# Attention scores in four column pieces set between transposes, and weighted values of two key tiles at a time

### What is the reference?

```python
scores = jnp.einsum('bhqd,bhkd->bhqk', query, key_) / jnp.sqrt(jnp.float32(D_K))
scores = scores + rel_bias.transpose(2, 0, 1)[None]
scores = jnp.where(mask, scores, -1000000000.0)
attn = jax.nn.softmax(scores, axis=-1)
x = jnp.einsum('bhqk,bhkd->bhqd', attn, value)
...
x = x + _L0_ffn_ref(_layernorm(x, axis=-1), ...)
```

### What does the change do?

Where there is no mask, the scores of a q tile are made in four matmuls of 256 columns, each just ahead of one of the first four transposes of that q tile, in place of two of 512 ahead of all eight. The semaphore for the scores is raised by the last piece. The weighted values keep their order of key tiles but come in q tiles 0, 2, 4 and 6 only, two key tiles in a row; q tiles 1, 3, 5 and 7 have none. The number of columns that pass through TensorE is the same; the score matmuls and their weight loads double in number.

```diff
--- before.py
+++ after.py
@@ -701,8 +701,8 @@
             k -= T_BANKS
 
 
-    VALUES_NEXT = {t: t - LAG for t in range(LAG, QT)}
-    VALUES_AFTER = {t: QT - LAG + t for t in range(LAG)}
+    VALUES_NEXT = {4: (0, 1), 6: (2, 3)}
+    VALUES_AFTER = {0: (4, 5), 2: (6, 7)}
 
     with ExitStack() as ctx:
         sb = lambda name, shape, dt: ctx.enter_context(nc.sbuf_tensor(name, shape, dt))
@@ -958,10 +958,23 @@
                 if kt == QT - 1:
                     ins.then_inc(values_ready, 1)
 
+            PIECES = 4
+            WIDE = S // PIECES
+
+            def score_piece(p, t, piece, masked):
+                slot = t % 2
+                bank = ps[:, 2 * slot + piece // 2, (piece % 2) * WIDE:(piece % 2 + 1) * WIDE]
+                keys = slice(piece * WIDE, (piece + 1) * WIDE)
+                ins = pe.matmul(bank, q_parts[:, p, t * P:(t + 1) * P], k_parts[:, p, keys],
+                                start=True, stop=not masked)
+                if masked:
+                    ins = pe.matmul(bank, exchange_b[:], penalty[:, slot, keys], start=False, stop=True)
+                if piece == PIECES - 1:
+                    ins.then_inc(scores_ready, 1)
+
             def head(i, p, masked):
                 n = i * 2 + p
                 for t in range(QT):
-                    slot = t % 2
                     if real(n):
                         if t == 0:
                             pe.wait_ge(q_loaded[p], (i + 1) * 2 * DMA)
@@ -970,14 +983,9 @@
                             pe.wait_ge(bias_done, QT * n + t - 1)
                         if masked:
                             pe.wait_ge(penalty_ready, QT * n + t + 1)
-                        for k in range(S // 512):
-                            bank = ps[:, 2 * slot + k]
-                            ins = pe.matmul(bank, q_parts[:, p, t * P:(t + 1) * P],
-                                            k_parts[:, p, k * 512:(k + 1) * 512], start=True, stop=not masked)
-                            if masked:
-                                ins = pe.matmul(bank, exchange_b[:], penalty[:, slot, k * 512:(k + 1) * 512],
-                                                start=False, stop=True)
-                        ins.then_inc(scores_ready, 1)
+                        if masked or t < LAG and not real(n, 1):
+                            for piece in range(PIECES):
+                                score_piece(p, t, piece, masked)
                     for idx in range(first_item[t], PER if t == QT - 1 else first_item[t + 1]):
                         kind, _, h = items[idx]
                         if not item_exists_at(n, idx):
@@ -989,6 +997,8 @@
                                 pe.wait_ge(probs_ready, QT * n + t - LAG + 1)
                             for k in range(4):
                                 kt = 4 * h + k
+                                if h == 0 and real(n) and not masked:
+                                    score_piece(p, t, k, masked)
                                 ins = pe.transpose(bank[:, k * P:(k + 1) * P],
                                                    probs[:, (t - LAG) % 4, kt * P:(kt + 1) * P], exchange[:])
                         elif kind == "sums":
@@ -1003,9 +1013,11 @@
                                                 start=True, stop=True)
                         ins.then_inc(item_ready, 1)
                     if t in VALUES_NEXT and real(n, 1):
-                        weighted_values(i if p == 1 else i - 1, 1 - p, n, VALUES_NEXT[t])
+                        for kt in VALUES_NEXT[t]:
+                            weighted_values(i if p == 1 else i - 1, 1 - p, n, kt)
                     if t in VALUES_AFTER and real(n, 2):
-                        weighted_values(i - 1, p, n, VALUES_AFTER[t])
+                        for kt in VALUES_AFTER[t]:
+                            weighted_values(i - 1, p, n, kt)
 
             with pe.If(all_kept == 1):
                 loops(pe, lambda i, p: head(i, p, False), True)
```

### What did one profiled run look like?

How to read it: one execution, slowest core, us unless ns; L and a number is a source line. 1 busy time by engine, 2 the same in 40 slices (tenths; PEclk the granted TensorE clock), 3 DMA queues, 4 the chain that set the end, 5 groups by cost and what they waited for, 6 DMA issues and landing times. The chain is left out here.

```text
span 2116.7 us, 44956 instructions
## 1 busy us (share of the span) xinstructions
PE 2086.6 (99%) x14482; PEld 1135.1 (54%) x14482; DVE 1495.1 (71%) x2467; ACT 1248.2 (59%) x2199; POOL 257.3 (12%) x547
## 2 busy tenths in 40 slices
PE   8999999999999999999999999799999999999999
PEld 5455546666666666666666666444444444444444
DVE  5655549888888988888898898565454555645442
ACT  4333349988898898888889889433222232323221
POOL 1100001211211121121112112100000000000000
PEclk9999999999999999999999999899999999999999
DMA  7766574333333333433333333354333333434200
GB/s 213 202 170 168 142 219 140 104 102 123 109 103 109 121 105 103 127 103 103 113 119 103 105 124 92 113 188 143 120 124 119 123 130 103 159 106 132 79 20 20
DMA packets 261813, 259.41 MB, mean 123 GB/s; under 512 B 152272, under 2 KB 202576, under 8 KB 261712
## 3 DMA queue, kind: packets, MB, share of 16 engines
q1 hardware_dynamic: 241744, 213.62, 32.8%
q0 software_dynamic: 20032, 45.30, 7.1%
HBM read 216.20 MB, written 42.47 MB: 122 GB/s over the span
## 5 line engine op out<-in xcount | busy, mean ns | idle before, releaser
L879 DVE CUSTOM_DVE_ANT_0 biased<-ps_attend,skew 128x1024 f32<-128x1024 f32 x512 | 626.4, 1224 | 110.1 <-PE ps_attend L975 71.3
L916 ACT ACTIVATE probs<-biased,neg_max 128x1024 f32<-128x1024 f32 x512 | 588.9, 1150 | 110.5 <-DVE neg_max L879 106.0
L992 PEld LDWEIGHTS ps_attend<-exchange,probs 128*128 128x128 f32 x4096 | 479.9, 141 | 103.0 <-ACT probs_T L929 3.6
L992 PE MATMUL ps_attend<-exchange,probs 128*128 128x128 f32 x4096 | 533.2, 273 | 1.2 <-ACT probs_T L929 1.0
L1173 ACT ACTIVATE hidden<-ps_feed,b1T 128x512 f32<-128x512 f32 x128 | 88.0, 687 | 506.3 <-PE ps_feed L1345 506.2
L1345 PE MATMUL ps_feed<-xT,w_cut 128*128 128x512 f16 x1536 | 349.8, 379 | 1.4 <-DVE xT L1235 1.4
L1355 PE MATMUL ps_feed<-w_cut,h_cut 128*128 128x512 f16 x1536 | 350.9, 379 | 0.0
L955 PE MATMUL ps_attend<-probs_T,v_head 128*32 128x256 f32 x4096 | 326.2, 390 | 0.2 <-DVE o_head L868 0.2
L929 ACT COPY probs_T<-ps_attend 128x512 f32<-128x512 f32 x576 | 319.1, 565 | 1.5 <-PE ps_attend L992 1.5
L975 PE MATMUL ps_attend<-k_parts,q_parts 128*128 128x512 f16 x1024 | 311.3, 386 | 4.4 <-issue 3.7
L895 DVE COPY probs_T<-ps_attend 128x512 f32<-128x512 f32 x448 | 304.5, 680 | 2.1 <-PE ps_attend L992 2.1
(11 more groups left out here) (92 smaller groups left out, 1554.2 us busy)
## 6 DMA issues: line engine op xcount, KB each, us to landing
weights_in<-in_w SPq DMA_DIRECT2D x128, 512.0 KB, 4.2
skew<-rel_scratch SPq DMA_DIRECT2D x64, 960.0 KB, 4.8
q_parts<-q_scratch SPq DMA_DIRECT2D x128, 128.0 KB, 2.7
k_parts<-k_scratch SPq DMA_DIRECT2D x128, 128.0 KB, 2.8
c_in<-in_ctx SPq DMA_DIRECT2D x8, 1024.0 KB, 6.5
x_in<-in_x POOLq DMA_DIRECT2D x8, 1024.0 KB, 8.0
k_scratch<-qk_cut SPq DMA_DIRECT2D x32, 256.0 KB, 3.2
v_scratch<-v_out SPq DMA_DIRECT2D x32, 256.0 KB, 4.4
```

Of the source, the lines that this page charges most:

```text
L879: dve.tensor_tensor_reduce(out=biased[:, t % 4], in0=ps[:, 2 * (t % 2):2 * (t % 2) + 2].rearrange("p b k -> p (b k)"), in1=skew[:, p, at:a ...
L916: act.activation(probs[:, unit % 4], biased[:, unit % 4], ACT.Exp, bias=neg_max[:, col:col + 1], scale=-1.0, accum_out=row_sum[:, par, uni ...
L992: ins = pe.transpose(bank[:, k * P:(k + 1) * P], probs[:, (t - LAG) % 4, kt * P:(kt + 1) * P], exchange[:])
```

### What were the times without the change?

| | |
|---|---|
| median of 3 runs | 2119.29 us (2117.79 to 2119.62) |
| profiled execution, its own time | 2118.3 us |
| its span in the trace | 2116.7 us |
| PE busy | 2086.6 us (99%) |
| PE weight loads busy | 1135.1 us (54%) |
| DVE busy | 1495.1 us (71%) |
| ACT busy | 1248.2 us (59%) |

### Did it help?

The edit cost 2.5% of the run time.

The kernel with the change takes 2170.94 us (median; 2170.26 to 2172.42) against 2118.54 us for the kernel before, measured beside it: ratio 1.0246, 95% interval 1.0229 to 1.0262. It is slower by 52 us, where 2083 us was forecast.

The account below looks back on a forecast made before the run. The prediction took TensorE to bound the attention at 16.07 us per head, above a 15 us floor for VectorE and ScalarE. Pairing saves net 0.58 us per head, 37 us over 64 heads, interleaving nothing: 2083 us, range 2048 to 2110.

Parts of the forecast that it names:

- TensorE paces the attention: In the attention, TensorE sets the time: 1.98 us per q tile from scores to scores, 16.07 us per head.
- a floor of 15 us for VectorE and ScalarE: Per head of attention, each is busy 14.4 us; with their handovers the floor was put near 15 us.
- TensorE's own sum: Per head on TensorE: 16.07 us, less 0.96 for four switches there and back, plus about 0.38 for small products standing alone.
- The gain of pairing, 37 us: In the values: fewer switches between transposes and 32-column tiles save net 0.58 us per head, 37 us over 64 heads.
- The interleaving: Score pieces between transposes: likelier no gain; if weight loads hide, up to 4 x 0.05 us a q tile, about 2054 us.
- The way to a slower kernel that was named: Three returns per q tile from transpose to score weights cost 0.10 us each, 2.4 per head, about 2234 us; slower 0.09.

### Why was the prediction wrong?

The main cause of the outcome: setting the score pieces between the transposes delays the last piece of every q tile by three transposes, 0.33 us. VectorE, which starts on a whole q tile when the last piece is done, starts 1.15 us behind the first score column in place of 0.82, the copies that free TensorE's banks come later, and TensorE waits for them. The same order also brings the first transpose 0.33 us closer to the first score column, so that it asks for its bank earlier; this is the smaller part, by the estimate further down. With the same matmuls and the same pairing, but all four pieces ahead of the transposes, the kernel took 2105.2 us; with the pieces between them 2170.9. The place of the pieces is worth 66 us.

- TensorE paces the attention: right for the kernel before (880.00 us busy of 880), and for its time alone. The prediction left a spare of one microsecond between TensorE's 16.07 us per head and a floor of 15 us for VectorE and ScalarE, and used it as if TensorE could not be made to wait above that floor. That floor says what these engines can do when their work is always ready. It says nothing of when it is ready.
- TensorE's own sum: right. Without waits, the steps after make 8 q tiles of 1.315 us, 4 pairs of 1.00 with 0.10 to get there, and 0.25 and 0.31 us for the two small products behind q tiles 3 and 5 that now stand alone: 15.48 us. Forecast was 16.07 - 0.58 = 15.49.
- The gain of pairing, 37 us: the mechanism was right, the size was not. The pairing alone gave 10.5 us, since about 0.45 of the 0.58 us saved per head came back as waits for banks.
- The interleaving was put at nothing, or at a gain of up to 0.2 us a q tile: this is the step that failed. On TensorE it is indeed neutral: steps of 0.11 us, so a transpose's time is not a weight load that could be hidden. But it was costed on TensorE alone. Alone it lost 25.5 us, 0.40 us per head, for it takes slack twice: the scores are done 0.33 us later, so all that follows on VectorE and ScalarE is later, while the first transpose comes 0.33 us earlier behind the first score column (0.11 in place of 0.44) and needs its bank earlier.
- The two parts add up to more than their sum: 10.5 us gained and 25.5 lost alone, 52 lost together. Both draw on one slack. Per head the waits are 0.45 us with the pairing alone, and 1.40 with both: 0.64 ahead of the scores of q tile 4, 0.15 ahead of those of q tile 6, 0.39 and 0.22 within the transposes of q tiles 6 and 2. 15.48 + 1.40 is 16.88 us; measured are 16.92 from one head to the next. In q tile 3 the pairing has removed the values (0.57 us) that covered ScalarE's copy, and the interleaving asks for the copied bank earlier and gets it later. With the pairs moved behind q tiles 3, 5, 7 and 1 the kernel took 2138.7 us, 32 less.
- The way to a slower kernel that was named, a switch of 0.10 us at each return to the score weights: wrong, every return takes 0.11 us in all, the length of a transpose. The outcome was slower by another way, one that the prediction did not list.

The Trainium skill, "TensorEngine Tiling (Array Packing)", Key Properties, states that changing the tiling mode, and not merely the tile, drains TensorE. The traces are in line with this, though no run here separates a drain from other costs of such a change: transposes and f16 scores, both 128 x 128, alternate without a gap, while a transpose and the 32-column values behind it lie 0.20 us apart where 0.11 is a transpose's length. The Trainium skill, "TensorE: Matmul & The Clock Gate", Back-to-back issue gap, gives 262 cycles for an isolated matmul of 256 columns; at 2.4 GHz that is an estimate of 0.109 us. At a granted clock of 1.00 the score pieces, each with a weight load of its own, are 0.11 us apart from what follows them.

What stays open is the exact split of the loss between the later scores and the earlier first transpose, since no run moves only one of them. The rows allow an estimate. ScalarE's copies in q tiles 1 and 3, with the change and then with the pairing alone:

```profile
810.74 0.56 ACT L929 COPY probs_T<-ps_attend 128x512 f32<-128x512 f32 x1
814.52 1.05 ACT L929 COPY probs_T<-ps_attend 128x512 f32<-128x512 f32 x2
...
812.70 0.56 ACT L929 COPY probs_T<-ps_attend 128x512 f32<-128x512 f32 x1
816.47 1.05 ACT L929 COPY probs_T<-ps_attend 128x512 f32<-128x512 f32 x2
```

A head takes 16.92 us with the change and 15.90 with the pairing alone. Of these 1.02 us, 0.34 lie ahead of the fifth transpose of q tile 6, which waits for VectorE's copy of q tile 5 (it starts 3.05 us behind the first score column of q tile 5, in place of 2.71), and 0.22 ahead of the fifth transpose of q tile 2, which waits for ScalarE's copy of q tile 1 (the copy begins 1.74 us behind the first score column of q tile 1, in place of 1.42). A fifth transpose stands 0.88 us behind the first score column in both orders, so these 0.56 us come of later scores. The other 0.45 lie between q tiles 3 and 5. There ScalarE's copy is only 0.10 us later behind the first score column of q tile 3 (1.57 in place of 1.47); the rest is that q tile 4 asks for its bank earlier and holds its first piece until it is free. By this estimate the later scores make about two thirds of the loss and the earlier need a third.

Two runs bear on it. With three pieces ahead of the transposes and only the last behind one of them the kernel took 2124.5 us, between 2105.2 and 2170.9, but that moves both. With the interleaving alone, issuing the first piece ahead of the first transposes' waits brought 4.8 us (2142.9 to 2138.1), too little to be told from the scatter.

### What carries over to other kernels?

Where a producer works in order and gets its buffers back from consumers, work moved within it is costed twice: by what it takes there, and by how much later its result is complete and how much earlier the next thing needs a buffer. Interleave into a stage only work that nobody waits for; what feeds the chain goes first and whole. Before a change that takes slack, list for each buffer how long ahead of its use it comes free now. Here the copy that frees the bank for q tile 4 began 1.04 us ahead of the transposes that need it (805.22 to 806.26), where 0.61 us is enough (816.47 to 817.08, with a wait): 0.43 us of slack. The pairing used it up and left a wait of 0.08 us there, the interleaving alone one of 0.23, and both together one of 0.64. Alone the one gained 10.5 us in the whole kernel and the other lost 25.5; together they lost 52.

### What did the runs show of the hardware?

An f32 transpose of 128 x 128 takes 0.11 us in a row of its kind and also between f16 matmuls of 256 columns: its time does not shrink when its weight load has a matmul to hide behind. Doubling the score matmuls with their weight loads (512 to 256 columns, all ahead of the transposes) changed the time from 2106.9 to 2105.2 us, less than the spread of the kernel before over its runs (2115.8 to 2121.3). From the first matmul of values to the next scores it is 1.00 us for two key tiles of f32 values in 32-column tiles, and 0.57 for one.
